# A different lead of the row maxima, four double reductions, the value bias moved, and four tokens to a partition

**Profiler page.** The page is one execution under the profiler, slowest core; times in us unless marked ns, Lnnn a source line. Parts: engine busy times, 40 slices in busy tenths (PEclk is TensorE's granted clock), DMA queues, the critical chain, the costliest instruction groups (busy, mean ns, idle before and its releaser), DMA issues.

```text
span 2407.8 us, 51776 instructions
## 1 busy us (share of the span) xinstructions
PE 2372.0 (99%) x19962; PEld 1574.0 (65%) x19962; DVE 2003.8 (83%) x3124; ACT 1715.7 (71%) x3279; POOL 1062.4 (44%) x1029
## 2 busy tenths in 40 slices
PE   7999999999999999999999999999999999999998
PEld 5775444444444444444444446999999988988898
DVE  7887999999999999999999983777777775555555
ACT  3444888888889888888888897777777763233332
POOL 3332455654324555445455333433443354445444
PEclk9997999999999999999999999999999999999999
DMA  8995454543323434444344333777777764334442
GB/s 283 341 315 179 138 171 140 173 151 109 90 80 106 133 114 134 120 115 127 107 125 119 109 107 115 241 245 237 236 240 246 237 192 126 106 105 128 131 110 88
DMA packets 219958, 383.28 MB, mean 159 GB/s; under 512 B 53908, under 2 KB 141076, under 8 KB 210596
## 3 DMA queue, kind: packets, MB, share of 16 engines
q1 hardware_dynamic: 181744, 219.30, 30.0%
q0 software_dynamic: 36880, 159.87, 20.8%
q10 hardware_dynamic: 1088, 0.79, 0.1%
HBM read 247.99 MB, written 140.31 MB: 161 GB/s over the span
## 4 chain that ended last, share of the span: by engine, by line
PE 91%; DVE 6%; issue 1%; ACT 1%; DMA 1%; POOL 0%; SPq 0%; DVEq 0%; ACTq 0%; POOLq 0%
PE ps L511 89%; PE ps L524 2%; DVE mx L965 2%; DVE mx L968 2%; DVE xn L939 0%; DVE stats L904 0%; DMA xr<-Xn 0%; SPq L1474 0%; DMA xt<-in_x 0%; POOL rstd L1173 0%; DVE qkL L955 0%; DMA OPS<-Alid 0%; DVE XL L947 0%; ACT qkH L794 0%; DVE WB0c L1067 0%
## 5 line engine op out<-in xcount | busy, mean ns | idle before, releaser
L965 DVE TENSOR_REDUCE mx<-ps 128x1 f32<-128x512 f32 x1316 | 826.1, 681 | 19.1 <-PE ps L511 19.0
L511 PE MATMUL ps<-OPS 54*128 54x512 f32 (+1 forms) x4096 | 787.6, 451 | 2.0 <-DMA OPS<-Alid 0.3
L511 PEld LDWEIGHTS ps<-OPS 54*128 54x128 f32 (+1 forms) x4096 | 373.1, 186 | 462.9 <-ACT pta L809 201.0
L809 ACT ACTIVATE pta<-ps 128x512 f32<-128x512 f32 x1024 | 541.0, 598 | 80.9 <-PE ps L511 67.9
L809 ACT ACTIVATE ptb<-ps 128x512 f32<-128x512 f32 x1024 | 538.5, 599 | 74.5 <-PE ps L511 73.6
L968 DVE TENSOR_REDUCE mx<-ps 128x2 f32<-128x1024 f32 x366 | 445.7, 1218 | 9.3 <-PE ps L511 2.5
L511 PE MATMUL ps<-OPS,WB 128*128 128x256 f32 (+2 forms) x2364 | 384.4, 315 | 3.1 <-DVE VB L1084 1.5
L511 PEld LDWEIGHTS ps<-OPS,WB 128*128 128x128 f32 (+1 forms) x2364 | 332.2, 182 | 28.2 <-issue 3.9
L511 PE MATMUL ps<-pta,VB 128*32 128x352 f32 (+1 forms) x4096 | 304.1, 392 | 0.1
L511 PE MATMUL ps<-ptb,VB 128*32 128x352 f32 (+1 forms) x4096 | 302.1, 390 | 0.0
L1222 POOL TENSOR_SCALAR m<-m 128x16 f32<-128x16 f32 x64 | 18.3, 286 | 475.8 <-DVE m L972 475.8
(11 more groups left out here) (169 smaller groups left out, 2925.0 us busy)
## 6 DMA issues: line engine op xcount, KB each, us to landing
OPS<-QKh SPq DMA_DIRECT2D x512, 64.0 KB
Xs<-zero POOLq DMA_DIRECT2D x71, 256.0 KB, 3.1
xr<-Xs SPq DMA_DIRECT2D x71, 256.0 KB
Ys<-VB SPq DMA_DIRECT2D x71, 256.0 KB
QKh<-qkH SPq DMA_DIRECT2D x16, 1024.0 KB, 7.0
QKl<-qkL SPq DMA_DIRECT2D x16, 1024.0 KB, 8.8
OPS<-QKl SPq DMA_DIRECT2D x256, 64.0 KB
asum<-Sd SPq DMA_DIRECT2D x64, 256.0 KB
```

The lines of the kernel that those rows point to most:

```text
L511: return self.e.matmul(o, l, r, start=start, stop=stop)
L809: self.e.activation(pt(m)[:, half * GT:(half + 1) * GT], ps[:, n % 3, :], ACT.Exp).then_inc(sem["exp"], 1)
L965: self.e.reduce_max(mx[:, r % 2, hh, i, half:half + 1], ps[:, bank, :], AX.X).then_inc(sem["mxred"], 1)
```

**Old kernel.**

- median of 3 runs: 2412.12 us (2408.34 to 2413.84)
- profiled execution: its time / its span: 2409.6 / 2407.8 us
- PE / weight loads / DVE / ACT / POOL busy: 99 / 65 / 83 / 71 / 44 % of the span
- mean granted TensorE clock: 0.991
- data moved: 383.28 MB, 159 GB/s

**Computes.**

```python
xn = layernorm(x)
Q = (xn @ Wq + bq).reshape(B, S, H, Hd); K = (xn @ Wk + bk)...; V = (xn @ Wv + bv)...
scores = einsum('bqhd,bkhd->bhqk', Q, K) * scale + alibi
o = einsum('bhqk,bkhd->bqhd', softmax(scores), V).reshape(B, S, D) @ Wo + bo
router = xf @ Wg; top 2 of 8 experts, softmax over the two
y = sum_e w_e * ((silu(xf @ W1_e) * (xf @ W2_e)) @ W3_e) + (silu(xf @ Ws1) * (xf @ Ws2)) @ Ws3
return x + o + y
```

**Modification.**

- In the projections, maxima are computed two at a time at listed places, in banks 2, 3 and 7 in turn, 56 units in all (before: up to four a group in bank 7 alone, 44 by the end). The first pair then runs in the same order as the others, one unit to a score (before: 13 units to 8 scores).
- Three of the last group's four value projections move into the first attention step. The transposes use banks 0 and 1 for every group.
- The fold of a pair's maxima is emitted behind the first unit of the next pair. Four of 16 unit pairs are reduced in one double instruction (before: six), from pair 2 on (before: 3). In pairs 0 and 1 the order of the units differs. The rows of maxima are stored and placed within the pair before their use.
- The value bias is no longer added to V; bv @ Wo is added once to the output bias.
- Four tokens in a row lie in one partition, so x, normed x, V and the output move in rows of 4 KB; Q and K are stored contiguously for each partition. The ALiBi constants follow the new order.

```diff
-AHEAD = 64
-UNITS = (0, 2, 5, 7)
+UNITS = (1, 5), (1, 3, 5, 7), (1, 2, 3, 5, 6, 7), (1, 3)
+MAX_BANKS = (2, 3, 7)
 ORDER = "SuSuSuPSuSuSuPSuSuP"
-ORDER0 = "SuuSuuSuuPSuSuuSuPSuuSuP"
-DOUBLE = (2, 4, 6, 10, 12, 14)
+FIRST_STEP = "SuSuSuLSuSuLSuSuLSu"
+DOUBLE = (2, 6, 10, 14)
...
-            for o in range(8):
+            for o in range(8 if g < NG - 1 else 5):
...
+                if o == 7 and g == 0:
+                    self.output_bias()
...
-                if g >= FIRST and o in UNITS and n < AHEAD:
-                    self.max_unit(n, 7)
-                    n += 1
-            self.finish_v(g)
+                if g >= FIRST and o in UNITS[max(g - NG + 4, 0)]:
+                    for i in range(2):
+                        self.max_unit(n, MAX_BANKS[n % 3])
+                        n += 1
+            if g < NG - 1:
+                self.finish_v(g)
...
-            for c in ORDER if r else ORDER0:
-                if c == "S":
+            for c in FIRST_STEP if s == 0 else ORDER:
+                if c == "L":
+                    last += 1
+                    self.project_v(NG - 1, last)
+                elif c == "S":
...
-                    if v == 1 and kc == (0 if r else 4) and r + 1 < NPAIR:
+                    if v == 0 and kc == 4 and r + 1 < NPAIR:
                         self.max_rows(r + 1)
...
-            elif kc == 6 and r == 0:
-                self.place_rows(1)
-            elif kc >= 4 and r >= 1:
+            elif kc == 6 and r + 1 < NPAIR:
+                self.place_rows(r + 1)
+            if kc >= 4 and r >= 1:
                 self.heads(r - 1, kc // 2 - 1)
...
-        QKh = dram("QKh", [2 * D, N])
+        QKh = dram("QKh", [NG, P, 4, GT])
...
-        x_v = t["x"].rearrange("b s d -> (b s) d").rearrange("(g j p) d -> g p j d", p=P, j=4)
+        x_v = t["x"].rearrange("b s d -> (b s) d").rearrange("(g p j) d -> g p j d", p=P, j=4)
...
+            def output_bias(self):
+
+                self.w.wait_ge("c_w", 64)
+                for c in range(2):
+                    q = self.mm(ps[:, 3, 0:D], bvc[:, c:c + 1].broadcast_to([P, P]), Wost[:, c, :], c == 0, c == 1)
+                q.then_inc(sem["obmm"], 1)
...
             def max_unit(self, n, bank=None):
...
-                    self.w.wait_ge("mxred", n)
+                    self.w.wait_ge("mxred", n - 2)
...
-                if u // 2 not in DOUBLE or r < 3:
+                if u // 2 not in DOUBLE or r < 2:
...
-                if u == 31:
-                    self.w.wait_ge("mxred", n + 1)
-                    self.w.wait_ge("mnl", r - 1)
-                    self.e.tensor_reduce(m16[:, r % 2, :, :], mx[:, r % 2, :, :, :], AX.X, ALU.max).then_inc(sem["m16"], 1)
+                if u == 0 and r:
+                    self.fold(r - 1)
+                elif n == 32 * NPAIR - 1:
+                    self.fold(r)
...
-                e.tensor_tensor(vs[:, k, :, 0:D], vs[:, k, :, 0:D],
-                                bvr[:, :].rearrange("p (u d) -> p u d", u=1).broadcast_to([P, 4, D]), ALU.add
-                                ).then_inc(sem["vad"], 1)
```

More of the change, by code:

```diff
@@ L58 @@
     "vst asd sdw asb ox0 ox1 zero wd xg0 xg1 sc0 sc1 wb0 wb1 wb2 xs0 xs1 xs2 xs3 yr0 yr1 xr0 xr1 oro ga0 ga1 ga2 ga3 res "
-    "xt qkmm vmm mxmm smm pv rtmm sct gmm up down sdn "
+    "xt qkmm vmm mxmm smm pv obmm rtmm sct gmm up down sdn "
     "wsplh woh xh qkh vev exp acc1 rte rtc wsh sch sg hh yev och "
-    "wspll bq wol st ag ve norm xl qkl mxred m16 mtr rcp rt rtw wslv scl hf hl ocl s1 gf fin "
-    "nhalf rstd lgc vad pad vcp ones zmem mng mnh mnl nrm rg rtd rtm rtp rtb rts wslp xb ya"
+    "wspll bq wol ob st ag ve norm xl qkl mxred m16 mtr rcp rt rtw wslv scl hf hl ocl s1 gf fin "
+    "nhalf rstd lgc pad vcp ones zmem mng mnh mnl nrm rg rtd rtm rtp rtb rts wslp xb ya"
 ).split()
@@ L143, in run @@
                         self.load_pair(r, 2 * (g - PAIR_AT[r]) + i)
-        self.begin_heads()
         for s in range(8 * NPAIR):
@@ L218, in attention @@
         if s % 2 == 0:
-            i = v = 0
-            for c in ORDER if r else ORDER0:
-                if c == "S":
+            i = v = last = 0
+            for c in FIRST_STEP if s == 0 else ORDER:
[3 more added lines that the diff above has]
+                elif c == "S":
                     if r < NPAIR:
@@ L234, in attention @@
                     v += 1
+            if s == 0:
+                self.finish_v(NG - 1)
+                self.begin_heads()
             if kc == 0:
                 self.next_pair(r)
-            elif kc == 6 and r == 0:
-                self.place_rows(1)
-            elif kc >= 4 and r >= 1:
+            elif kc == 6 and r + 1 < NPAIR:
+                self.place_rows(r + 1)
+            if kc >= 4 and r >= 1:
                 self.heads(r - 1, kc // 2 - 1)
@@ L264, in next_pair @@
                 self.load_pair(r + 3, i)
-            if i == 1 and 1 <= r and r + 1 < NPAIR:
-                self.place_rows(r + 1)
         if r >= 2:
@@ L280, in project_v, with output_bias @@
     def project_v(self, g, j): pass
+    def output_bias(self): pass
     def store_qk(self, g): pass
@@ L335, in rows, with unit @@
     return w.rearrange("(c p) n -> p c n", p=P)
+def unit(n):
+    r, u = divmod(n, 32)
+    if r < 2:
+        return r, 1 - u % 2, u // 4, u // 2 % 2
+    return r, 1 - u // 2 % 2, u // 4, u % 2
 def up_index(g, j):
@@ L364, in build @@
         Xn = dram("Xn", [N, D])
-        QKh = dram("QKh", [2 * D, N])
-        QKl = dram("QKl", [2 * D, N])
+        QKh = dram("QKh", [NG, P, 4, GT])
+        QKl = dram("QKl", [NG, P, 4, GT])
         Vd = dram("Vd", [N, D])
@@ L375, in build @@
         Md = dram("Md", [2, 32 * P])
-        x_v = t["x"].rearrange("b s d -> (b s) d").rearrange("(g j p) d -> g p j d", p=P, j=4)
[L378 to L381, removed]
+        x_v = t["x"].rearrange("b s d -> (b s) d").rearrange("(g p j) d -> g p j d", p=P, j=4)
+        out_v = out.rearrange("b s d -> (b s) d").rearrange("(g p j) d -> g p j d", p=P, j=4)
+        xn_v = Xn.rearrange("(g p j) d -> g p j d", p=P, j=4)
+        v_v = Vd.rearrange("(g p j) n -> g p j n", p=P, j=4)
+        v_rows = Vd.rearrange("(b f p c) n -> b f p c n", p=P, c=4, f=2)
         otd_v = OTd.rearrange("(b c j) (h f d) n -> b c f (j h) d n", b=NB, c=2, h=2, f=2)
@@ L410, in build @@
         Wvst = sbuf(A, "Wvst", [P, 2, D + NE])
-        Wv = {k: sbuf(A, "Wv" + k, [P, 2, D + NE], F32R) for k in ("h", "l")}
         bqk = sbuf(A, "bqk", [P, 4])
-        bvr = sbuf(A, "bvr", [P, D])
         nhalf = sbuf(A, "nhalf", [P, 4])
@@ L423, in build @@
         vs = sbuf(A, "vs", [P, 2, 4, D + NE])
+        Wv = {k: sbuf(A, "Wv" + k, [P, 2, D + NE], F32R) for k in ("h", "l")}
+        bvc = sbuf(A, "bvc", [P, 2])
         Wost = vs[:, 1, 0:2, 0:D]
@@ L527, in columns @@
                 w = self.w
-                b = 2 * (g % 2)
                 w.wait_ge("c_ident", 16)
                 w.wait_ge("norm", 2 * g + 2)
-                w.wait_ge("xh", g - 1)
-                w.wait_ge("xl", g - 1)
+                w.wait_ge("xh", g)
+                w.wait_ge("xl", g)
                 for c in range(2):
                     for j in range(4):
-                        last = self.turn(ps[:, b + c, j * P:(j + 1) * P], xn[:, g % 3, j, c * P:(c + 1) * P])
+                        last = self.turn(ps[:, c, j * P:(j + 1) * P], xn[:, g % 3, j, c * P:(c + 1) * P])
                 last.then_inc(sem["xt"], 1)
@@ L558, in project_v @@
                 k = g % 2
-                bank = self.project_bank(8 * g + 4 + j)
+                if g < NG - 1 or j == 0:
+                    bank = self.project_bank(8 * g + 4 + j)
+                else:
+                    bank = 3
+                    self.w.wait_ge("mxred", ring.turns[0][1])
+                    self.w.wait_ge("vev", 4 * g + j)
                 self.mm3(ps[:, bank, 0:D + NE], [(XH[:, k, c, j * P:(j + 1) * P], XL[:, k, c, j * P:(j + 1) * P],
@@ L573, in ring_bank @@
                 else:
-                    self.w.wait_ge("vev", 4 * NG)
+                    self.w.wait_ge("qkh", 4 * NG)
+                    self.w.wait_ge("qkl", 4 * NG)
+                    self.w.wait_ge("vev", 4 * (NG - 1) + 1)
                     if at == 3:
@@ L579, in max_unit @@
             def max_unit(self, n, bank=None):
-                r, u = divmod(n, 32)
-                hh, i, half = 1 - u // 2 % 2, u // 4, u % 2
+                r, hh, i, half = unit(n)
                 k, h0 = r % 4, 64 * hh
@@ L597, in scores @@
                     self.w.wait_ge("xl", NG)
+                if n == 2:
+                    self.w.wait_ge("mxred", ring.turns[0][1])
                 self.w.wait_ge("exp", n - 2)
@@ L614, in values @@
                         self.w.wait_ge("acc1", r)
-                        self.w.wait_ge("xh", NG)
-                        self.w.wait_ge("xl", NG)
+                        self.w.wait_ge("vev", 4 * NG)
                     for hh in range(2):
@@ L781, in columns @@
```

(67 more changed lines are left out.)

**Forecast.** The prediction took VectorE to bound the part where the change acts. It summed 2412 - 7 (units) - 4 (drain) - 8 (seam) + 8 (fewer doubles) = 2401 us and forecast 2400 us, range 2387 to 2414.

**After the run.** Change in run time: -0.22%.

The kernel after takes 2405.32 us (median of 20 runs, 2393.25 to 2415.08), the kernel before 2409.81 us (20 runs, 2407.18 to 2416.13). The ratio is 0.9978, 95% interval 0.9968 to 0.9988: 0.2% faster. The span of the profiled execution goes from 2407.8 to 2405.2 us. Behind this small number stand two large ones of opposite sign.

What follows compares the result with a forecast made beforehand.

Steps and rivals of the forecast that it cites:

- 12 fewer units, -7 us: In the VectorE-bound part: projections hold 56 units, not 44, so 12 fewer remain at 0.606 us each, -7 us.
- a shorter drain, -4 us: In the drain, where scores run alone: 56 exponentials and not 64 on ScalarE, -4 us.
- the strongest way to slower: Half clock stays between projections and attention, single reductions cost their full 17 us: 2418 us; slower overall given 0.15.
- Fewer doubles cost +8 us: In attention on VectorE: 118 double reductions become 236 single ones, +17 us at most, put at +8 us.
- the 6.3 us of idle before the doubles: VectorE's idle time ahead of double reductions in attention; expected to go partly, lowering their replacement's cost from +17 us.
- The seam, -8 us: Between projections and attention: alternating banks and interleaved first step close the 4.3 us stretch and end half clock, -8 us.
- the half clock: Granted clock half until about 245 us, after the projections; expected to go, about 15% of 36 us, 6 chances in 10.
- Wide rows and the bias that leaves GpSimd count nothing, the projections' chain is TensorE: In the projections: wide rows and GpSimd's bias add lie off the path, which is TensorE's; nothing counted.
- VectorE sets the pace in steady attention: From 400 to 800 us VectorE is the bound, busy 396 of 400 us at the full granted clock.

**Why the prediction was right in its number and wrong in much of its working.**

The time forecast was 2400 us, measured are 2405.32. That is luck, a sum in which errors cancelled: 37.7 us of delay that stood nowhere in it were nearly balanced by doubles whose price had the wrong sign (forecast +8 us, measured about -12) and by 11.9 us gained in the projections, where the forecast counted nothing beyond the units moved.

**The main cause of the outcome.** The change makes the kernel quicker by 30.0 us up to the end of the first pair of heads, and loses 23.3 us again in the 63 pairs that follow. The loss comes from the exchange of row maxima (transpose, store to DRAM, placing in the operands), which now starts late in a pair, together with a lead of 56 units, with which a pair's maxima are complete only 8 units into the pair ahead of it. TensorE then waits for the placed maxima at pair boundaries, 32.9 us in 36 waits; before it didn't wait for them. With the store of the maxima moved two key chunks earlier and the loads for a later pair behind it, the kernel took 2366.96 us; with the lead alone put back to 64 units 2371.79 us; and the late exchange alone, put into the kernel before, took 2406.7 us, no loss. So it takes both.

The 63 pairs took 1224.2 us before, 1209.8 with the change and its exchange put earlier, and 1247.5 with the change as it is. So the late exchange costs 37.7 us at this lead, and the rest of the change gains 14.4 us, of which 12.4 are the four doubles in place of six. The cost is larger than the waits; the granted clock fell in such stretches too, to 0.95 in the mean from 260 to 400 us against 1.00 with the exchange earlier. Why 8 units of lead matter so much, when the transpose stands at the same step either way, is argued only: GpSimd waits in program order for the fold of the maxima, so its bulk transfers (zero fills, expert weights) start later in the pair and come closer to the store of the maxima. No run isolates this. Two stores of maxima fit it: one issued behind the loads took 5.48 us to land, and one issued ahead of them, in the variant with the earlier exchange, took 6.00 us, both while GpSimd's zero fills and expert weights were in the DMA engines. In these two the transfer was no quicker, so what the earlier exchange gave there is its start, 3.9 us into the pair and not 7.9. The spread of the runs fits too: 2393 to 2415 us after, 2364 to 2367 us with the earlier exchange.

**"12 fewer units, -7 us, and a shorter drain, -4 us": the step that failed.** The forecast priced the lead (56 units at the end of the projections) as work moved out of the part that VectorE paces. The lead is also the slack of the exchange, and the row that mattered stood nowhere in the sum: the diff moves the store from the first to the third step of a pair and the placing behind the loads. With 64 units in place of 56 the kernel gained 33.5 us, of which the work moved explains about 1 us by estimate. No run contradicts the two terms as prices of work; what failed is that nothing stood beside them for the wait. The prediction's sentence on the strongest way to slower named the clock and the reductions, not this.

**"Fewer doubles cost +8 us": wrong in sign.** The forecast was that 118 fewer double reductions cost VectorE time. With six doubles a pair put back in place of four, in the variant with the earlier exchange, the kernel took 13.6 us more (2380.59 and not 2366.96). By mean durations a double is 144 ns cheaper than two singles. From start to start it is 60 ns cheaper, and with six doubles VectorE stood idle for 3.3 of 300 us in which it was never idle with four, while TensorE's weight loads waited for doubles 123 times (36.1 us). That the wait for two banks at once is the reason is read from these rows; no run has more banks. The prediction saw the overlap and the 6.3 us of idle before the doubles, and weighed them as a discount, not as the larger term.

**"The seam, -8 us": it fits, as far as the runs can tell.** The forecast was that the stretch in which TensorE follows VectorE and the half clock behind it would go. The last group's transposes, which stand two groups ahead of attention, start at 180.84 us before and at 168.91 us after, by the chains of waits:

```profile
180.84 1.02 PE ps L524 x8
```

```profile
168.91 1.02 PE ps L540 x8
```

So of the 30.0 us, 11.9 are there by then and 18.1 come behind. The last group's projections start at 192.53 us before and at 182.30 after:

```profile
192.53 0.50 PE L511 MATMUL ps<-XH,Wl 128*128 128x512 f32 x1
```

```profile
182.30 0.50 PE L527 MATMUL ps<-XH,Wl 128*128 128x512 f32 x1
```

From there to the end of the first pair it took 57.0 us before and 37.2 now, 19.8 less. But this stretch also holds 20 units fewer (the first pair had 52 and has 32), about 12 us by estimate at 0.606 us each. Some 8 us are left, which is what the forecast had put on the seam. The granted clock was 0.50 from 210 to 245 us before and is 0.95 from 210 to 220 us and 1.00 from 220 to 245 us now; a shorter dip is left (0.88 from 200 to 210 us). Ahead of the fall, TensorE had followed seven VectorE reductions for 4.3 us; with three banks in turn, and scores and value projections interleaved, that stretch is gone. No run parts the clock, the interleaving and the 20 units, so the split is an estimate.

**"Wide rows and the bias that leaves GpSimd count nothing, the projections' chain is TensorE": wrong for the bias.** In three early groups, without units, before and after (41.8 to 74.1 us and 40.2 to 69.7 us, from one start of transposes to the third behind it):

```profile
L939 DVE TENSOR_SCALAR xn<-xt,mv,rstd 128x256 f32<-128x256 f32 x12 | 12.0, 1044 | 1.5 <-POOL rstd L1173 1.5
L511 PE MATMUL ps<-XH,Wl 128*128 128x512 f32 x24 | 9.9, 413 | 2.4 <-ACT qkH L794 2.4
...
L1189 POOL TENSOR_TENSOR vs<-vs,bvr 128x1024 f32<-128x1024 f32 x3 | 7.6, 2542 | 0.0
```

```profile
L527 PE MATMUL ps<-XH,Wl 128*128 128x512 f32 x24 | 9.7, 405 | 0.0
...
L977 DVE TENSOR_SCALAR xn<-xt,mv,rstd 128x256 f32<-128x256 f32 x12 | 5.3, 485 | 1.4 <-POOL rstd L1217 1.4
```

The means of the normalization on VectorE, 1044 and 485 ns, hide what happens. The single instructions, before and after (minimum, median and maximum in ns):

```profile
L939 DVE TENSOR_SCALAR xn<-xt,mv,rstd x12: 399/408/2969, 42.6 to 70.1; 128x256 f32<-128x256 f32 x12
```

```profile
L977 DVE TENSOR_SCALAR xn<-xt,mv,rstd x12: 395/406/737, 41.0 to 65.5; 128x256 f32<-128x256 f32 x12
```

Once a group, where GpSimd's bias add of 2542 ns runs beside it, one normalization takes almost 3 us (2969 ns at most), while the median in the same kernel is 408 ns. It is held for about 2.56 us, the length of the add. Without the add TensorE's 2.4 us of waiting for the evacuation go as well. Three groups take 29.5 and not 32.3 us. The Trainium skill says in "SBUF — State Buffer", section "SBUF: two separate sides", that VectorE in a two-port mode and GpSimd hold one pair of ports exclusively, the loser fully blocked; an instruction held for the whole length of the add agrees with it. The wide rows changed in the same kernel. The long instruction is the bias's, but no run parts the share of the rows in the 2.8 us of the three groups from it.

By the end of the groups without units 4.4 us are gained (transposes at 69.7 and not 74.1 us). The other 7.5 us come in the groups with units, mostly from the couples: the change puts two units side by side, from different halves of the array's rows. A unit between two projections took TensorE 0.43 us to its successor's start in the kernel before (112.56 to 112.99 us), and two units in a couple take 0.43 us. With four units a group, two couples in place of four singles save 2 x 0.43 us, and a group takes 10.9 and not 11.8 us. With both units of a couple from one half it took 0.66 us. "TensorEngine Tiling (Array Packing)" of the Trainium skill, section "Key Properties", says that changing the tiling mode drains the engine. The trace agrees in so far as a second unit in the same half added 0.23 us, where a unit alone took 0.43: about 0.2 us go with the change from projections to units and back.

**Right in the prediction:** that VectorE sets the pace in steady attention once nothing else interferes (with the exchange put earlier it is busy 400.00 of 400 us from 400 to 800 us), that the half clock at the seam goes, and the direction of the whole.

**What to carry to other kernels.**

A lead has two values: the work that it moves, and the slack of the round trip that hangs on it. Before a lead is shortened, follow the round trip step by step, in the order of the queue that carries it, and issue small transfers on the critical path ahead of the bulk loads of the same queue (here 7 us of issues). When a change moves many parts and the time little, mark the ends of the stages in both traces: here two stage marks showed -30 and +23 us behind a difference of 4.5 us in the medians. Price a wide instruction from start to next start, with the banks it holds, not by its mean duration. When a mean duration changes, look at the single instructions: here it was one of four that took seven times as long.

**What the runs showed of the hardware that I had not expected.**

- Two 52x512 matmuls in different halves of the array take 0.43 us between projections, two in the same half 0.66 us, and one alone 0.43 us.
- A GpSimd add of 2542 ns held one VectorE instruction of 0.4 us that read one SBUF tensor for the add's whole length (2969 ns).
- A store of 16 KB to DRAM took 5.48 us to land behind 12 loads of 64 KB, and 6.00 us ahead of such loads, with GpSimd's bulk transfers in the DMA engines both times.
- Behind attention the kernel after lost 4.1 us against before in the profiled execution, 2.9 us of it in TensorE's busy time of the first 70 us (63.09 against 65.94); the variant with the earlier exchange lost 1.9 us (936.0 against 934.1). Over the other variants, whose code behind attention is the same, the figure runs from 934.9 to 941.3 us, so it may be no more than scatter between executions. This stays open.
